# First x cast from its f32 residual load, first key and value weights in four parts

### Which function is being tuned?

```
# feed-forward (first and last layer)
x_prev = x shifted by one token
xr = mu_r * x + (1 - mu_r) * x_prev ;  xk = mu_k * x + (1 - mu_k) * x_prev
r = sigmoid(xr @ W_r.T) ;  k_act = square(relu(xk @ W_k.T))
ffn = r * (k_act @ W_v.T)

x = x + 0.5 * ffn(layernorm(x))
x = x + attn(layernorm(x))      # gated linear attention, layernorm, output projection
x = x + 0.5 * ffn(layernorm(x))
```

### What does the change do?

The casting load of x of step 0 is left out. The f32 load of step 0 no longer waits for the value weights and is issued right after the vectors; VectorE casts it into `xb` in four pieces, and ScalarE squares it from f32. `wkf` and `wvf` of the first layer are loaded in four parts of 256 rows, each with its own semaphore; the key stage of step 0 waits for them part by part, and its value stage does the first six tiles with the contraction outermost, waiting for the parts as it goes. The rest of the kernel only counts its semaphores anew.

```
@@ -206,6 +206,9 @@
     s_betab = sem("beta_cast")
     s_w = [{n: sem(f"w{p}_landed_{n}") for n in names}
            for p, names in enumerate([["wkf", "wr", "wvf", "wq", "wk", "wv", "wg", "wo"], ["wkf", "wr", "wvf"]])]
+    s_wk0 = [sem(f"wkf_rows_landed_{c}") for c in range(4)]
+    s_wv0 = [sem(f"wvf_rows_landed_{c}") for c in range(4)]
+    v_cast = sem("x0_cast")
     s_wst = {n: sem("w_stored_" + n) for n in ["wkf", "wr", "wvf", "wo"]}
     s_wo_raw = sem("wo_raw_landed")
     s_wo_sc = sem("wo_scaled")
@@ -279,7 +282,6 @@
                         e.wait_ge(s_xo[h], 16 * (F + 1))
                         load(i + 1, h)
 
-            e.wait_ge(s_w[0]["wvf"], 16)
             for h in range(2):
                 load(0, h)
             for i in range(A0):
@@ -334,6 +336,12 @@
                 e.dma_start(out=dst.rearrange("p (i e) -> p i e", i=NJ),
                             in_=d_w[name].rearrange("(i p) e -> p i e", p=128)).then_inc(s, 16)
 
+            def wload_rows(name, dst, sems):
+                for c in range(4):
+                    e.dma_start(out=dst[:, 2 * D * c:2 * D * c + 2 * D].rearrange("p (i e) -> p i e", i=2),
+                                in_=d_w[name][256 * c:256 * c + 256].rearrange("(i p) e -> p i e", p=128)
+                                ).then_inc(sems[c], 16)
+
             def xbload(i):
                 for h in range(2):
                     if i > 0:
@@ -360,11 +368,10 @@
                     e.wait_ge(evA[n % 3], n // 3 + 1)
                 e.dma_start(out=d_x2[z // NJ, z % NJ], in_=xa[z % 4][:]).then_inc(s_xao[z % 4], 16)
 
-            xbload(0)
-            wload("wkf", W[0]["wkf"], s_w[0]["wkf"])
+            wload_rows("wkf", W[0]["wkf"], s_wk0)
             wload("wr", W[0]["wr"], s_w[0]["wr"])
             xbload(1)
-            wload("wvf", W[0]["wvf"], s_w[0]["wvf"])
+            wload_rows("wvf", W[0]["wvf"], s_wv0)
             e.dma_start(out=mask[:], in_=d_maskf[:, :]).then_inc(s_mask, 16)
             for i in range(A0):
                 xbload(i + 2)
@@ -417,6 +424,8 @@
                     e.wait_ge(a_rs, rows_done(L - 1))
                 for j in range(NJ):
                     e.wait_ge(s_squares, squares0 + j + 1)
+                    if L == 0:
+                        e.wait_ge(v_cast, j + 1)
                     if s_src is not None:
                         e.wait_ge(s_src[j // 4], src0)
                     for g, (ones, buf) in enumerate([(onesneg, src), (onesneg, src),
@@ -433,7 +442,10 @@
                 return i
 
             def xstats(i):
-                stats(lx(i), xb, xsq, s_xb, 16 * (i + 1), a_xsq, NJ * i)
+                if i == 0:
+                    stats(0, xb, xsq, None, 0, a_xsq, 0)
+                else:
+                    stats(lx(i), xb, xsq, s_xb, 16 * i, a_xsq, NJ * i)
 
             def ystats(a):
                 stats(ly(a), yraw[a % 2], ysq, None, 0, v_ysq, NJ * a)
@@ -465,8 +477,8 @@
 
             def ffn_k(i, m):
                 F, wt = fidx(i), W[phase(i)]["wkf"]
-                if m == 0 and F % NG == 0:
-                    e.wait_ge(s_w[phase(i)]["wkf"], 16)
+                if m == 0 and i == F2:
+                    e.wait_ge(s_w[1]["wkf"], 16)
                 p = fbank(i, "K", m)
                 for k in range(NJ):
                     if m == 0:
@@ -487,8 +499,8 @@
 
             def ffn_v(i, m):
                 F, wt = fidx(i), W[phase(i)]["wvf"]
-                if m == 0 and F % NG == 0:
-                    e.wait_ge(s_w[phase(i)]["wvf"], 16)
+                if m == 0 and i == F2:
+                    e.wait_ge(s_w[1]["wvf"], 16)
                 p = fbank(i, "V", m)
                 for k in range(NJ):
                     if m == 0:
@@ -498,8 +510,9 @@
 
             def ffn_first():
 
-                e.wait_ge(s_w[0]["wkf"], 16)
                 for k in range(NJ):
+                    if k % 2 == 0:
+                        e.wait_ge(s_wk0[k // 2], 16)
                     e.wait_ge(v_xk, k + 1)
                     for m in range(6):
                         n = mm(P[m][:, :], col(W[0]["wkf"], k, m), xk[0][:, tile(k)],
@@ -516,8 +529,18 @@
                         bcast_mean(lx(1))
                     elif m == 7:
                         bcast_rstd(lx(1))
-                for m in range(NJ):
-                    ffn_v(0, m)
+                for k in range(NJ):
+                    if k % 2 == 0:
+                        e.wait_ge(s_wv0[k // 2], 16)
+                    e.wait_ge(v_kact, k + 1)
+                    for m in range(6):
+                        p = fbank(0, "V", m) if k == 0 else P[FU[0, "V", m] % 6]
+                        n = mm(p[:, :], col(W[0]["wvf"], k, m), kact[0][:, tile(k)],
+                               start=(k == 0), stop=(k == NJ - 1))
+                        if k == NJ - 1:
+                            n.then_inc(t_v, 1)
+                ffn_v(0, 6)
+                ffn_v(0, 7)
 
             def ffn(i):
                 nxt = i + 1 < NSTEP
@@ -706,11 +729,14 @@
         @block.scalar
         def scalar(e):
             def squares(i, j):
-                if j % 4 == 0:
-                    e.wait_ge(s_xb[j // 4], 16 * (i + 1))
+                if j % 4 == 0 and i > 0:
+                    e.wait_ge(s_xb[j // 4], 16 * i)
+                elif j % 4 == 0:
+                    e.wait_ge(s_xr[j // 4], 16)
                 if j == 0 and i > 0:
                     e.wait_ge(t_stat, lx(i - 1) + 1)
-                e.activation(xsq[:, tile(j)], xb[:, tile(j)], AF.Square).then_inc(a_xsq, 1)
+                src = xb if i > 0 else xres
+                e.activation(xsq[:, tile(j)], src[:, tile(j)], AF.Square).then_inc(a_xsq, 1)
 
             def ln_mean(L):
                 e.wait_ge(t_stat, L + 1)
@@ -1221,6 +1247,10 @@
             e.wait_ge(s_vecs, 16)
             e.tensor_scalar(vecs[:, 32:48], vecs[:, 0:16], 1.0, -1.0, ALU.mult, ALU.add).then_inc(s_mum1, 1)
             e.wait_ge(s_mum1, 1)
+            for p in range(4):
+                if p % 2 == 0:
+                    e.wait_ge(s_xr[p // 2], 16)
+                e.tensor_copy(xb[:, 1024 * p:1024 * p + 1024], xres[:, 1024 * p:1024 * p + 1024]).then_inc(v_cast, 2)
             var(0)
             for p in range(4):
                 x_centre(0, p)
```

### Where does the old version spend its time?

The page is one execution under the profiler, slowest core; times in us unless marked ns, Lnnn a source line. Parts: engine busy times, 40 slices in busy tenths (PEclk is TensorE's granted clock), DMA queues, the critical chain, the costliest instruction groups (busy, mean ns, idle before and its releaser), DMA issues.

```text
span 2763.2 us, 54129 instructions; the slowest of 8 cores (2759.1 to 2763.2 us)
## 1 busy us (share of the span) xinstructions
PE 2706.4 (98%) x17580; PEld 1273.8 (46%) x17580; DVE 2089.2 (76%) x3570; ACT 1388.4 (50%) x2846; POOL 218.5 (8%) x365
## 2 busy tenths in 40 slices
PE   6999999999999999999999999999989999999999
PEld 2444444444444444444444444444444444444444
DVE  5777777777578877878877878877787777777775
ACT  3545555455454455444555544555534555455551
POOL 1000000000001101111101111101111000000000
PEclk9999999999999999999999999999999999999999
DMA  9747885675313233443223344233366444454442
GB/s 152 184 108 190 189 158 150 147 159 138 98 32 89 59 68 73 85 91 89 60 71 72 83 91 89 57 73 72 83 176 161 119 117 138 107 137 134 96 138 92
DMA packets 218412, 305.54 MB, mean 111 GB/s; under 512 B 77856, under 2 KB 127008, under 8 KB 217120
## 3 DMA queue, kind: packets, MB, share of 16 engines
q0 software_dynamic: 79632, 134.27, 25.1%
q1 hardware_dynamic: 138512, 167.81, 21.1%
HBM read 243.35 MB, written 109.05 MB: 128 GB/s over the span
## 4 chain that ended last, share of the span: by engine, by line
PE 93%; DVE 3%; DMA 2%; issue 2%; ACT 1%; DVEq 0%; POOL 0%; ACTq 0%; POOLq 0%
PE P L409 93%; DMA s_xb<-x 1%; DVE s_xk L990 0%; DMA x<-s_xa 0%; DVE s_xb L966 0%; DVE s_lam L1123 0%; DVE s_st L1167 0%; DVE s_hp L1153 0%; DVE s_xa L1201 0%; DVE s_k L1140 0%; DVE s_la L1125 0%; ACT s_s L769 0%; ACT s_xsq L713 0%; DVE s_d L984 0%; DMA s_xa<-x 0%
## 5 line engine op out<-in xcount | busy, mean ns | idle before, releaser
L409 PE MATMUL P<-s_xk,s_W_wkf 128*128 128x512 bf16 x2048 | 457.1, 382 | 12.2 <-DMA s_W_wkf<-wkf 6.1
L409 PE MATMUL P<-s_kact,s_W_wvf 128*128 128x512 bf16 x2048 | 447.6, 379 | 5.3 <-DVE s_tr L1010 4.7
L409 PE MATMUL P<-s_xr,s_W_wr 128*128 128x512 bf16 x2048 | 448.2, 379 | 0.6 <-DVE s_xr L994 0.6
L762 ACT ACTIVATE s_kr<-P 128x512 bf16<-128x512 f32 x256 | 149.4, 596 | 402.6 <-PE P L409 361.6
L1010 DVE SCALAR_TENSOR_TENSOR s_tr<-P,s_s 128x512 bf16<-128x512 f32 x256 | 176.0, 691 | 197.9 <-PE P L409 187.5
L409 PEld LDWEIGHTS P<-s_xk,s_W_wkf 128*128 128x128 bf16 x2048 | 198.9, 98 | 253.2 <-issue 19.0
L409 PEld LDWEIGHTS P<-s_kact,s_W_wvf 128*128 128x128 bf16 x2048 | 200.2, 98 | 247.3 <-issue 7.2
L409 PEld LDWEIGHTS P<-s_xr,s_W_wr 128*128 128x128 bf16 x2048 | 200.1, 98 | 242.2 <-issue 1.6
L409 PE MATMUL P<-s_xn,s_W_wk 128*128 128x512 bf16 x1024 | 243.1, 380 | 4.4 <-DVE s_k L1140 2.6
L769 ACT ACTIVATE s_s<-P 128x512 bf16<-128x512 f32 x256 | 148.6, 597 | 194.8 <-PE P L409 194.4
L409 PE MATMUL P<-s_xn,s_W_wq 128*128 128x512 bf16 x1024 | 242.2, 379 | 2.5 <-DVE s_q L1134 2.5
(11 more groups left out here) (101 smaller groups left out, 3457.1 us busy)
## 6 DMA issues: line engine op xcount, KB each, us to landing
s_xres<-x SPq DMA_DIRECT2D x64, 1024.0 KB, 8.3
s_xb<-x POOLq DMA_DIRECT2D x96, 512.0 KB, 8.5
x<-s_xres SPq DMA_DIRECT2D x32, 1024.0 KB, 6.8
s_xa<-x POOLq DMA_DIRECT2D x128, 256.0 KB, 3.8
x<-s_xa POOLq DMA_DIRECT2D x128, 256.0 KB, 3.8
o<-s_xres SPq DMA_DIRECT2D x32, 1024.0 KB, 4.8
s_W_wkf<-wkf POOLq DMA_DIRECT2D x1, 2048.0 KB, 22.6
s_W_wr<-wr POOLq DMA_DIRECT2D x1, 2048.0 KB, 34.2
```

The costliest lines, as they stand in the source:

```text
L409: return e.matmul(*args, skip_group_check=True, **kw)
L762: e.activation(kr[m % 2][:], P[n % 6][:, :], AF.Relu).then_inc(evF[n % 6], 1)
```

### How long did it take before?

| | |
|---|---|
| time, median of 3 runs | 2766.36 us (2766.01 to 2766.84) |
| profiled execution's own time | 2765.06 us |
| its span, slowest core (all 8) | 2763.2 us (2759.1 to 2763.2) |
| TensorE matmul busy | 2706.4 us, 98% |
| VectorE busy | 2089.2 us, 76% |
| ScalarE busy | 1388.4 us, 50% |
| granted TensorE clock, all cores | 0.995 to 0.996 |
| first 26 us: TensorE busy | 4.42 us |
| 58.8 to 74.6 us: TensorE busy | 13.83 of 15.80 us |

### Did it help?

New time over old: 1.0019, so close to no change.

The changed kernel takes 2771.71 us against 2766.54 us before (medians of all 17 runs each): the ratio is 1.0019, with a 95% interval of 1.0010 to 1.0027. That is 5.2 us more, where 1.7 us less was forecast; it lies outside the range.

A forecast was written before the change was run, and what follows sets the result against it. TensorE, 98% busy, was taken as the bound, movable only by when it starts running without gaps, 71.27 us, set by VectorE's gate. An earlier key stage and load of x of step 1 take 1.7 us off: 2764.7 us, range 2761.7 to 2767.6.

The forecast's parts named there:

- Hence no loss of x: Start of step 0: f32 load of x ends near 12.6 us against 13.3 for the cast load; VectorE's casts return about as much.
- The prediction's strongest case for a loss: Start of step 0: f32 load shares DMA engines with key weights, lands 4 us later; everything behind slips some 3 us, 2769.5 us.
- The key stage some 1.5 us earlier: Key stage of step 0, begun at 25.98 us: weights in parts, on a queue without x first, let it start earlier.
- 1.2 us of slack on TensorE's side: Statistics of step 1: squares of x done at 47.97 us, TensorE started the sums only at 49.17 us.
- let the arrival move 2 us ahead: Load of x of step 1, at ScalarE at 45.78 us: gains some 2 us from the weights' stream starting earlier.
- That half of the change is worth nearly nothing: Value stage of step 0, contraction outermost: it waited only 0.61 us for weights; VectorE reaches the gates only near 70 us.

### Why was the prediction wrong?

**The cause.** The change takes x of step 0 from the head of one queue, where the weights waited behind it, and puts it on a second queue beside them. Both queues run on the same DMA engines. From 9 to 21.4 us the packets of the key weights took 75.4% of the engines' time and those of x 30.6% (their times overlap), and the second half of x arrived at 18.8 to 21.4 us instead of 12.3 to 13.5. Everything in the first step hangs on that half, since the layernorm needs all of x. With the key weights held until x had landed, the same f32 load was through at 11.1 to 12.5 us; with the cast load of x put back alone, the kernel took 2766.6 us beside 2765.8 us for the kernel before (ratio 1.0002, 0.9992 to 1.0011); with the x part alone it took 2769.6 us beside the same 2765.8 (ratio 1.0013, 1.0002 to 1.0023), 3.8 us more. So the late x of step 0 is the main cause: without it 0.8 us is left of a loss of 5.2, and the interval of its ratio takes in none. What makes up the difference between 3.8 and 5.2 us was not separated from the spread between chips; x was about 1 us later with the weights in four parts than in one piece.

**Two queues on one set of engines.** The page "DMA: Bandwidth & Descriptors" of the Trainium skill says in the section "Issuing engines are not separate DMA queues" that DMAs of all issuing engines run on the same 16 DMA engines and interleave, and in "Queues, rings and completion order" that each engine goes round-robin between its queues, packet by packet. The trace agrees that both queues advance at once; it shows no even split, with 747 packets of weights against 498 of x in those 12.4 us, and a packet of weights took 0.20 us (75.4% of 16 times 12.4 us, over 747), one of x 0.12 us. Whether what this view counts as a packet is what the page means by one, no run here shows; so the turns themselves are not tested.

**The step that failed: "Hence no loss of x".** The prediction let the f32 load end near 12.6 us, by the 11.1 us that such a load had taken beside two cast loads near 60 us. That row was a median over two halves issued together; taken by themselves, they took 8.5 and 13.6 us:

```profile
s_xres<-x SPq DMA_DIRECT2D x1, 1024.0 KB, 8.5
s_xres<-x SPq DMA_DIRECT2D x1, 1024.0 KB, 13.6
```

And there was little beside them. Two cast loads of 0.5 MB were issued 3.5 and 4.7 us later and one of 2 MB 5.4 us later, and from 58.5 to 71 us their queue (q0) moved 0.36 MB against 2.08 MB of x:

```profile
q1 hardware_dynamic: 1049, 2.08, 65.6%
q0 software_dynamic: 352, 0.36, 19.3%
```

At the start the weights begin to move between 6 and 9 us and do not end while the second half of x is under way. The landing of that half was needed, and it came near 20 us. A row for a load under contention can only be carried over with its contention.

**The prediction's strongest case for a loss was this one**, with too small a size: it had the f32 load share the engines with the key weights, x land 4 us later and the end at 2769.5 us. x landed some 7 us later. The end did not slip by as much, since the key stage had waited for its weights before: on the slowest cores 8.0 us of delay became 6.2 us at the start of the key stage, and over the eight cores the last two value tiles moved from a median of 71.1 to 76.1 us. The forecast range, 2761.7 to 2767.6 us, left this out.

**"The key stage some 1.5 us earlier" was right in itself and worth nothing.** With the cast load of x back and the weights in parts, the key stage began at 22.5 to 24.3 us, about 2 us before the 25.2 to 26.3 of the kernel before, and the time did not fall (2766.6 us beside 2765.8). The chain of waits of the kernel before ran through the load of x of step 1, which ScalarE waited for until 45.78 us on the slowest core; that arrival, not TensorE's first stages, set when VectorE reached the gates. The prediction saw the arrival and 1.2 us of slack on TensorE's side, but then let the arrival move 2 us ahead, with a stream of weights that starts earlier because x is no longer at its head. With the cast load back, x heads the queue again and its arrival stays (44.3 to 46.6 us against 44.2 to 45.9), so that run does not test this step; the x part alone does. There the gate weights, which lie ahead of x of step 1 in the queue, were issued at 2.59 us instead of 4.05, and took 36.3 us to land instead of 34.2, on the same core. First the kernel before, then the x part alone:

```profile
s_W_wr<-wr POOLq DMA_DIRECT2D x1, 2048.0 KB, 34.2
```

```profile
s_W_wr<-wr POOLq DMA_DIRECT2D x1, 2048.0 KB, 36.3
```

So they landed near 38.9 us instead of 38.3: the stream gained nothing. That x on its second queue still took a share of the same engines fits this; no run tests it apart.

**"That half of the change is worth nearly nothing" was right** for the value stage with the contraction outermost: with the cast load of x back, the last two tiles began at 69.8 to 72.1 us with it and at 70.3 to 71.5 us without, always after a wait for VectorE's gate.

**Two arrivals share one stream.** Holding the weights for all of x brought x of step 0 early, and made x of step 1 late, 47.3 to 51.0 us: 2770.9 us beside 2765.8 us for the kernel before. Holding them for the first half only gave 2769.1 us beside 2767.7. In both, the last two value tiles began 25.5 us after ScalarE started on the second half of x of step 1, on every core, as they did on the slowest core of the kernel before; so its later arrival is what held them. What one arrival gained the other lost, in part or whole, and neither run was faster than the kernel before.

### What carries over to other kernels?

When the start of a kernel is bound by its loads, as here, a second queue can take the order away and gain nothing for it. Put what the first stage needs whole ahead of the rest in one queue. Holding the rest back by a wait also brought x early here, but no such run was faster than the kernel before: price the later loads that this delays. When a wait is to be shortened, look in the chain of waits for the arrival that sets the next stage: 2 us won on the key stage were lost again in waits for work that hung on another load.

### What was not expected of the hardware?

**The share of two queues.** One queue of casting loads and one of plain loads, both with work, did not get equal parts: 1.44 MB written in bf16 against 0.99 MB in f32. Alone, the second half of x followed the first by 2.6 to 3.5 us; beside the weights by 8.8 to 12.2 us, over the kernels with and without parts.

**The gap before a cast load.** With the weights held for x, GpSimd issued them from 12.69 us on, right behind the landing of x. It was at the issuing of the four parts for 3.07 us. The DMA view from 12 to 17 us, in slices of 0.125 us (busy tenths, then GB/s), shows the engines empty until about 15.9 us, 3.2 us after the issuing began:

```profile
DMA  0000000000000000000000000000000499879899
GB/s 0 0 0 0 0 0 0 0 0 0 0 0 0 0 0 0 0 0 0 0 0 0 0 0 0 0 0 0 0 0 0 49 197 131 115 98 213 147 180 197
```

By estimate that gap is a good part of what the wait cost, since x of step 1 came some 3 to 5 us later than before. With the weights issued at the landing of the first half, from 10.14 us on, the second half was under way in most of it. In the changed kernel, where the weights were issued at the start beside the f32 load of x, their first packets came later still, between 6 and 9 us, at least 4 us after the first issue at 1.57 us.

**TensorE's clock after a short wait.** After the wait for the gate, of 2.35 us, the 16 matmuls of the last two value tiles took 5.2 to 5.3 us on four cores of the changed kernel and 3.61 us on the other four; before, on two and six. The windows view of the changed kernel's slowest core (stretch, length, busy time and count of each engine, granted clock, DMA share, GB/s) shows a granted clock of 0.68 there, so part of it at the lower of the two levels, 1.2 instead of 2.4 GHz:

```profile
77.80:83.20 5.40, 5.33 (x17) 2.12 (x18) 4.98 (x7) 0.00 (x0) 0.00 (x0) 0.68 1.09 159
83.20:90.00 6.80, 6.80 (x33) 3.13 (x32) 6.49 (x9) 1.19 (x2) 0.00 (x0) 1.00 1.09 197
```

Cores with the same wait went either way, so the runs do not tell what decides it. It is worth 1.7 us to a core there, and may be part of why the changed kernel's slowest core ended 7.1 us later while its value tiles were 6.6 us late; no run separates it.
